# Gated attention over a context: the softmax cross-attention rebuilt per sequence, its keys and values projected ahead in the routing stage

### What is the reference?

```python
x = x + tanh(g_xattn[0]) * linear_attention(layernorm(x), ctx)        # no softmax
x = x + tanh(g_ffn[0])   * top1_experts(layernorm(x))                 # 8 experts, hidden 1024
x = x + tanh(g_xattn[1]) * head_attention(layernorm(x), ctx)          # the block rebuilt here
x = x + tanh(g_ffn[1])   * two_local_layers(layernorm(x))             # window attention + gated MLP

def head_attention(xq, xc):                       # 16 heads of 16
    q = layernorm(heads(xq @ Wq), ln_g, ln_b) * 4
    k, v = heads(xc @ Wkv)                        # keys and values from the context alone
    k = layernorm(k, ln_g, ln_b)
    p = softmax(q @ k.T)                          # 256 x 256 for each head and sequence
    return (p @ v) @ Wp + bp
```

### What does the change do?

Keys and values of all 8 sequences are projected, normed and put in their final layout once, in a stage that merges routing and experts; the context is loaded into the buffers of the third tile's expert weights, and that tile's weights are asked for when the last key projection is done. The cross-attention then runs per sequence, 4 steps of 4 heads each (32 steps in all). The queries and keys of a quad's heads lie on four groups of 32 partitions, and each score matmul takes one group of rows. The exponentials no longer give sums; the sums come from four more matmul groups against ones, and the product is divided per 128 x 256 chunk by a reciprocal on VectorE. Norms are taken token-major with bn_stats, and their scaling is on GpSimd. start_layers is gone: the cross-attention ends with its norm, and it loads the layers' weights at its start. The last layer transposes its result and writes it token-major, in one more slot of its loop.

```diff
--- before.py
+++ after.py
...
-def route(nc, io, sh):
+def route_and_experts(nc, io, sh):
...
+        ctx = [w1[U - 1][:].rearrange("p c n -> p (c n)"), w2[U - 1][:].rearrange("p c n -> p (c n)")]
...
+                for n in range(PAIRS):
+                    for c in range(C):
+                        sp.dma_start(ctx[c][:, n * W:(n + 1) * W], io["ctxT"][:, c, n * W:(n + 1) * W]).then_inc(ctx_in[n], 16)
+                sp.wait_ge(routed, 1)
...
                 sp.wait_ge(scattered, 16 * NT)
                 load_rows(0)
+                sp.wait_ge(k_ready.sem, k_ready.at(KVS - 1, 1))
                 load_weights(0, [2])
...
+                def project_values(n):
+                    if n % 2 == 0:
+                        pe.wait_ge(ctx_in[n // 2], 16 * C)
+                    pe.wait_ge(v_copied.sem, v_copied.at(n - 2, 1))
+                    for t in range(2):
+                        for c in range(C):
+                            mm = nc.tensor.matmul(ps_h[n % 2][:, t * D:(t + 1) * D], ctx[c][:, (2 * n + t) * P:(2 * n + t + 1) * P],
+                                                  wkv[:, c, D:2 * D], start=(c == 0), stop=(c == C - 1))
+                    mm.then_inc(v_ready.sem, 1)
+                def project_keys(n):
+                    pe.wait_ge(k_scaled.sem, k_scaled.at(n - 2, 1))
+                    for t in range(2):
+                        for c in range(C):
+                            mm = nc.tensor.matmul(ps_h[2 + n % 2][:, t * D:(t + 1) * D], ctx[c][:, (2 * n + t) * P:(2 * n + t + 1) * P],
+                                                  wkv[:, c, 0:D], start=(c == 0), stop=(c == C - 1))
+                    mm.then_inc(k_ready.sem, 1)
+                def turn_keys(n):
+                    pe.wait_ge(k_scaled.sem, k_scaled.at(n, 1))
+                    for t, copied in ((0, even_k), (1, odd_k)):
+                        pe.wait_ge(copied.sem, copied.at(n - 1, 1))
+                        for q in range(4):
+                            mm = nc.tensor.transpose(ps_y[t][:, q * P:(q + 1) * P], spaced[n % 2][:, t, q, :], ident)
+                        mm.then_inc(turned_k.sem, 1)
...
+                for n in range(KVS):
+                    project_values(n)
+                pe.wait_ge(centred, 1)
+                project_keys(0)
+                project_keys(1)
+                for n in range(KVS):
+                    turn_keys(n)
+                    if n + 2 < KVS:
+                        project_keys(n + 2)
+                pe.wait_ge(even_k.sem, even_k.at(KVS - 1, 1))
...
+                def copy_odd_keys(n):
+                    act.wait_ge(turned_k.sem, turned_k.at(2 * n + 1, 1))
+                    nc.scalar.activation(k_all[:, :, (2 * n + 1) * P:(2 * n + 2) * P], ps_y[1][:].rearrange("p (q t) -> p q t", q=4),
+                                         ACT.Identity, scale=cols[:, 0:1], bias=cols[:, 1:2]).then_inc(odd_k.sem, 1)
...
+                def scale_keys(n):
+                    dve.wait_ge(k_rstd.sem, k_rstd.at(n, 2))
+                    dve.wait_ge(turned_k.sem, turned_k.at(2 * n - 3, 1))
+                    nc.vector.tensor_tensor(spaced[n % 2].rearrange("p t q (j n) -> p (t q j) n", n=2 * D1)[:, :, 0:D1],
+                                            by_head(ps_h[2 + n % 2][:]), spread(rn[n % 2][:], D1, 2), ALU.mult).then_inc(k_scaled.sem, 1)
+                def sum_keys(n):
+                    dve.wait_ge(k_squared.sem, k_squared.at(n, 1))
+                    dve.wait_ge(k_rstd.sem, k_rstd.at(n - 1, 1))
+                    nc.vector.tensor_reduce(ss[:], by_head(sq[n % 2]), AX.X, ALU.add).then_inc(k_summed.sem, 1)
+                def copy_even_keys(n):
+                    dve.wait_ge(turned_k.sem, turned_k.at(2 * n, 1))
+                    nc.vector.tensor_scalar(k_all[:, :, 2 * n * P:(2 * n + 1) * P], ps_y[0][:].rearrange("p (q t) -> p q t", q=4),
+                                            cols[:, 0:1], cols[:, 1:2], ALU.mult, ALU.add).then_inc(even_k.sem, 1)
+                dve.wait_ge(head["in"], 80)
+                centre_heads(wkv[:, :, 0:D]).then_inc(centred, 1)
+                dve.wait_ge(cleared, 1)
+                sum_keys(0)
+                scale_keys(0)
+                sum_keys(1)
+                scale_keys(1)
+                for n in range(KVS):
+                    copy_even_keys(n)
+                    if n + 2 < KVS:
+                        sum_keys(n + 2)
+                        scale_keys(n + 2)
+                then(centre_heads(wq[:]))
...
+                def scores(g):
+                    unit, k = g // Q, g % Q
+                    if k == 0:
+                        pe.wait_ge(q_copied.sem, q_copied.at(unit, ST))
+                    pe.wait_ge(exp_done.sem, exp_done.at(g - 1, N))
+                    for u in range(2):
+                        for j in range(N):
+                            rows = slice(j * G, (j + 1) * G)
+                            mm = nc.tensor.matmul(ps_s[j][:, u * S:(u + 1) * S], qT[unit % 2][rows, k, u * P:(u + 1) * P],
+                                                  k_all[rows, k, unit * S:(unit + 1) * S], start=True, stop=True)
+                            if u:
+                                mm.then_inc(s_ready.sem, 1)
+                def turn_probs(g, j):
+                    pe.wait_ge(exp_done.sem, exp_done.at(g, j + 1))
+                    if j < 2:
+                        pe.wait_ge(last_copied.sem, last_copied.at(g - 1, j + 1))
+                    else:
+                        pe.wait_ge(first_copied.sem, first_copied.at(g, j - 1))
+                    for k in range(2):
+                        for u in range(2):
+                            mm = nc.tensor.transpose(ps_t[j % 2][:, k * S + u * P:k * S + (u + 1) * P],
+                                                     prob[j][:, u, k * P:(k + 1) * P], ident)
+                    mm.then_inc(t_ready.sem, 1)
+                def values(g):
+                    unit, c, odd = g // Q, g % Q // 2, g % 2
+                    if not odd:
+                        pe.wait_ge(o_done.sem, o_done.at(unit, 2 * c))
+                    pe.wait_ge(first_copied.sem, first_copied.at(g, 2))
+                    pe.wait_ge(last_copied.sem, last_copied.at(g, 2))
+                    for kind in range(2):
+                        for k in range(2):
+                            for j in range(N):
+                                of = ones[:, odd, :] if kind else v_all[:, ST * unit + k, N * c + j, odd, :]
+                                mm = nc.tensor.matmul(ps_o[j * G:(j + 1) * G, kind * S:(kind + 1) * S], of, probT[g % 2][j][:, k, :],
+                                                      start=(kind == 0 and odd == 0 and k == 0), stop=(odd == 1 and k == 1),
+                                                      skip_group_check=True)
+                    mm.then_inc(pv_ready.sem, 1)
...
+                    def tick(p):
+                        if is_step(g + p - 1):
+                            for j in range(3):
+                                turn_probs(g + p - 1, j)
+                        if is_step(g + p):
+                            scores(g + p)
+                        if is_step(g + p - 1):
+                            turn_probs(g + p - 1, 3)
+                        if p == 0 and is_unit(i + 1):
+                            turn_normed(i + 1)
+                        if p == 1 and is_unit(i - 1):
+                            output(i - 1)
+                        if p == 2 and is_unit(i + 1):
+                            turn_heads(i + 1, 0)
+                        if p == 3 and is_unit(i - 1):
+                            turn_out(i - 1)
+                        if is_step(g + p - 1):
+                            values(g + p - 1)
+                        if p == 0 and is_unit(i + 1):
+                            project(i + 1)
+                        if p == 1 and is_unit(i + 2):
+                            turn_x(i + 2)
+                        if p == 2 and is_unit(i + 1):
+                            turn_heads(i + 1, 1)
+                    for p in range(Q):
...
+                def exps(g, j):
+                    act.wait_ge(peaked.sem, peaked.at(g, j + 1))
+                    act.wait_ge(t_ready.sem, t_ready.at(g - 1, j + 1))
+                    for u in range(2):
+                        op = nc.scalar.activation(prob[j][:, u, :], ps_s[j][:, u * S:(u + 1) * S], ACT.Exp, bias=peak[j][:, u:u + 1])
+                    op.then_inc(exp_done.sem, 1)
+                def copy_last(g, j):
+                    act.wait_ge(t_ready.sem, t_ready.at(g, j + 1))
+                    act.wait_ge(pv_ready.sem, pv_ready.at(g - 2, 1))
+                    nc.scalar.copy(probT[g % 2][j][:].rearrange("p k q -> p (k q)"), ps_t[j % 2][:]).then_inc(last_copied.sem, 1)
...
+                    def tick(p):
+                        if is_step(g + p - 1):
+                            copy_last(g + p - 1, 2)
```

(160 more changed lines are left out.)

903 lines of the change are left out of this document (371 added, 532 removed).

### Where does the old version spend its time?

How to read it: one execution, slowest core, us unless ns; L and a number is a source line. 1 busy time by engine, 2 the same in 40 slices (tenths; PEclk the granted TensorE clock), 3 DMA queues, 4 the chain that set the end, 5 groups by cost and what they waited for, 6 DMA issues and landing times.

```text
span 1468.5 us, 22407 instructions
## 1 busy us (share of the span) xinstructions
PE 1329.4 (91%) x6946; PEld 913.4 (62%) x6946; DVE 654.6 (45%) x1606; ACT 722.1 (49%) x1972; POOL 434.5 (30%) x481
## 2 busy tenths in 40 slices
PE   7995299996799898999788999999999999999987
PEld 3552288885475665757245666766666666666665
DVE  1223001100485766748455545455545455555432
ACT  3331134342575849576345545555545555545542
POOL 0000400001062635526055333343333343433310
PEclk9997599998899999999989999999999999999999
DMA  3020779995000000000300000001001000000000
GB/s 126 15 96 0 261 269 326 315 312 192 18 16 15 14 0 29 0 1 1 131 1 1 1 1 1 1 1 44 1 15 39 20 1 8 8 8 8 8 8 15
DMA packets 57584, 85.50 MB, mean 58 GB/s; under 512 B 7404, under 2 KB 45504, under 8 KB 57504
## 3 DMA queue, kind: packets, MB, share of 16 engines
q1 hardware_dynamic: 54864, 77.30, 15.9%
q0 software_dynamic: 2640, 7.21, 1.4%
HBM read 74.27 MB, written 10.22 MB: 58 GB/s over the span
## 4 chain that ended last, share of the span: by engine, by line
PE 46%; issue 2%; POOL 1%; ACT 1%; DVE 1%; ACTq 0%; POOLq 0%; PEldq 0%; DVEq 0%
PE l_bank L1470 12%; PE l_bank L1426 11%; PE l_bank L1480 6%; PE l_bank L1447 4%; PE l_ps_o L1407 3%; PE l_ps_s L1382 3%; PE l_ps_t L1394 3%; PE l_ps_t L1439 2%; PE l_bank L1460 1%; PE l_bank L1454 1%; POOL l_R L1748 1%; POOL l_R L1761 0%; ACT l_prob L1599 0%; DVE x_all L1885 0%; POOL l_prob L1739 0%
## 5 line engine op out<-in xcount | busy, mean ns | idle before, releaser
L1739 POOL TENSOR_TENSOR l_prob<-l_prob,l_rsum 128x768 f32<-128x768 f32 x64 | 94.0, 1469 | 418.1 <-DVE l_rsum L1825 418.1
L1426 PE MATMUL l_bank<-wqkv,l_hT 128*128 128x512 f32 x384 | 190.5, 622 | 6.1 <-ACT l_hT L1586 6.1
L789 POOL TENSOR_TENSOR h_prob<-h_prob,h_rsum 128x512 f32<-128x512 f32 x128 | 132.8, 1041 | 179.2 <-DVE h_rsum L1088 178.3
L1470 PE MATMUL l_bank<-l_centred,w 128*128 128x256 f32 (+1 forms) x768 | 176.9, 382 | 1.4 <-ACT l_centred L1652 1.4
L1599 ACT ACTIVATE l_prob<-l_prob,l_peak 128x128 f32<-128x128 f32 (+1 forms) x256 | 114.2, 448 | 81.4 <-DVE l_peak L1818 81.3
L1470 PEld LDWEIGHTS l_bank<-l_centred,w 128*128 128x128 f32 (+1 forms) x768 | 131.8, 178 | 33.4 <-issue 9.8
L888 PE MATMUL h_ps_s<-h_kT,h_qT 128*128 128x256 f32 x512 | 136.0, 390 | 9.8 <-ACT h_kT L971 9.6
L1016 ACT ACTIVATE h_prob<-h_ps_s,h_peak 128x256 f32<-128x256 f32 x256 | 119.4, 476 | 49.6 <-DVE h_peak L1081 49.6
L1818 DVE CUSTOM_DVE_ANT_0 l_prob<-l_ps_s,l_mask 128x128 f32<-128x128 f32 (+1 forms) x256 | 76.0, 351 | 106.6 <-PE l_ps_s L1382 106.6
L1426 PEld LDWEIGHTS l_bank<-wqkv,l_hT 128*128 128x128 f32 x384 | 68.6, 194 | 74.7 <-issue 74.0
L888 PEld LDWEIGHTS h_ps_s<-h_kT,h_qT 128*128 128x128 f32 x512 | 88.7, 191 | 36.4 <-issue 19.2
(11 more groups left out here) (202 smaller groups left out, 2180.8 us busy)
## 6 DMA issues: line engine op xcount, KB each, us to landing
m_w<-W SPq DMA_DIRECT2D x46, 1024.0 KB, 7.7
wqkv<-F_wqkv SPq DMA_DIRECT2D x2, 1536.0 KB, 6.3
sorted_x<-a_zeros SPq DMA_DIRECT2D x1, 2944.0 KB, 11.6
m_b<-b SPq DMA_DIRECT2D x23, 128.0 KB, 9.1
m_xr<-sorted_x SPq DMA_DIRECT2D x23, 128.0 KB, 6.2
sorted_y<-m_y POOLq DMA_DIRECT2D x23, 128.0 KB, 6.3
w<-F_w SPq DMA_DIRECT2D x2, 1364.0 KB, 7.8
a_ctx<-ctxT SPq DMA_DIRECT2D x4, 512.0 KB, 4.3
```

The costliest lines, as they stand in the source:

```text
L789: nc.gpsimd.tensor_tensor(prob[s % PROBS][:], prob[s % PROBS][:], spread(rsum[:, s % PROBS, :], S, 2), ALU.mult).then_inc(prob_done.sem, 1)
L1426: mm = nc.tensor.matmul(ps("qkv"[n] + str(t), unit)[:], hT[:, c, t * P:(t + 1) * P], wqkv[:, c, n * INNER:(n + 1) * INNER], start=(c == 0) ...
L1470: mm = nc.tensor.matmul(to[0:m, n * S:(n + 1) * S], w1[:, c, start:start + m], centred[:, c, :], start=(c == 0), stop=(c == C - 1))
L1739: nc.gpsimd.tensor_tensor(blocks, blocks, spread(rsum[g % 2][:, :, 1:4], P, 3), ALU.mult).then_inc(prob_done.sem, 1)
```

### What were the times without the change?

| measure | value |
|---|---|
| measured time | 1469.56 us (1469.2 to 1469.93) |
| profiled execution: its own time, its span | 1470.17 us, 1468.5 us |
| TensorE matmul busy | 1329.4 us, 91% |
| TensorE weight load busy | 913.4 us, 62% |
| ScalarE busy | 722.1 us, 49% |
| VectorE busy | 654.6 us, 45% |
| GpSimd busy | 434.5 us, 30% |

### Faster or slower?

The edit saved 2.8% of the run time.

The changed kernel takes 1427.20 us, the median of four runs (1425.24 to 1432.88), beside 1469.74 us for the kernel before (1469.2 to 1470.37). The ratio is 0.9716, with a 95% interval from 0.9695 to 0.9737: faster by 42.5 us. The profiled execution took 1426.8 us and its span is 1424.8 us.

A forecast was written before the change was run, and what follows sets the result against it. Bound taken: a chain of engines within each barrier-parted stage. Cross-attention 319 us, a gain of 48; routing adds 20, the tail 4: 1469.6 - 48 + 20 + 4 = 1446 us, 8 times in 10 between 1410 and 1475.

The forecast's parts named there:

- the main term: Cross-attention scores: four groups of 32 rows overlap, four heads cost one's 1.06 us, some 100 us of TensorE go.
- the shorter fronts: Start of the cross-attention: about 14 us of its front go.
- the dropped norm stage: Norm stage behind the cross-attention: its 20 us go.
- the longer tail: End of the last layer: its longer tail costs 4 us.
- scores, maxima, exponentials and turns wait for one another: Cross-attention steps: single score banks make these wait, so a step takes 8.6 us where TensorE needs 7.5 us.
- 8.6 us a step: Cross-attention: time taken for each step of four heads, 32 x 8.6 = 275 us in all.
- the fill: Start of the cross-attention: 30 us to fill, on top of the 275 us of steps.
- the drain: End of the cross-attention: 14 us to drain, on top of the 275 us of steps.
- 7.5 us a step: Cross-attention: TensorE's need per four-head step, with scores, 16 transposes, values, sums, projections and turns.
- Routing: Routing before the experts: the key chain runs on beyond the scatter and delays the experts by some 20 us.
- The value projections: Routing: value projections fill TensorE's idle time there, with no work from 168 to 172 us.
- the time before: Kernel before: cross-attention from 356.00 us and the norm stage to about 723, 367 us together.

### Why was the prediction right?

The prediction said 1446 us, 1410 to 1475, faster with a chance of 0.82; the kernel took 1427.2 us, 0.9716 times the time before. The direction and the main term were right, and the gain was almost twice the 24 us forecast.

- **The main cause.** The score matmuls of four heads run side by side on four groups of 32 rows. The prediction took it from the value matmuls, which overlapped on groups of columns, that rows would overlap alike. They do: TensorE's time for scores fell from 136.0 to 39.5 us. With this alone undone, each score matmul over all 128 rows, the scores took 117.4 us and the kernel 1486.9 us, 59.7 us more than the changed kernel and 1.2% more than the kernel before (0.9 to 1.5%). So row tiling carries the gain; the shorter fronts, the moved projections and the dropped norm stage don't pay for the sums by matmul and the longer tail without it. What the shorter fronts and the dropped norm stage are worth by themselves was not run. The Trainium skill, "TensorE: Matmul & The Clock Gate", in its section "Measured speedup vs the span model", gives 3.07 times for four row tiles of 32 rows and 512 columns; here, at 256 columns, the two kernels that differ in this alone have 117.4 / 39.5 = 2.97, which agrees.
- **What a microsecond of TensorE is worth.** The prediction said that scores, maxima, exponentials and turns wait for one another, so that TensorE's work is not the whole step. Measured by the busy time of the changed groups, that seems to take a good part: 59.7 of 77.9 us show when the row tiling is undone (0.77), 26.8 of 37.3 when the key and value projections' share of TensorE is done again in the cross-attention (0.72), and 20.4 of 34.0 come back when the sums are left out (0.60). But groups overlap. From the experts to the local layers TensorE as a whole was busy 61.7 and 34.4 us longer and 30.2 us less in these three runs, and the stretch moved by 58.2, 29.9 and 20.7 us: 0.94, 0.87 and 0.68. So TensorE, with small waits, sets the pace of the changed kernel's steps: work added to it shows nearly whole. The waiting that the prediction spoke of appears when work is taken away: without the sums TensorE stood idle 9.5 us longer, behind VectorE's copy of the queries and GpSimd's scaling.
- **The waits that are left.** In the steps, from 410.7 to 660 us, TensorE is idle for 39.4 us, and the largest wait, 20.0 us, is for VectorE's copies that empty the banks of the transposes; 13 of these 20 us come in nine waits that each follow a reciprocal of 1756 ns on VectorE. The Trainium skill, "TensorEngine Tiling (Array Packing)", section "PSUM Bottleneck", says that tiling speeds up TensorE but not the emptying of its banks, which may then bound the work. This wait is no case of that: with the row tiling undone it came to 21.9 us.
- **The term that was mis-sized: 8.6 us a step.** It was 7.92 us (31 steps from 400.97 to 646.35 us), which in 32 steps is 22 us less; the fill took back 4.6 of them and the drain about 5. The prediction added the busy times of TensorE's groups to 7.5 us a step and put waits of 1.1 us on top. The waits were about right: from 410.7 to 660 us TensorE is busy 209.9 of 249.3 us, so a step has 6.7 us of work and 1.3 of waiting. The 7.5 were too many, since groups overlap: from the experts to the local layers TensorE's groups add up to 249.7 us while the engine is busy for 230.8. Each group's busy time is a union within that group only.
- **Filling and draining.** The fill, taken at 30 us from the last result of the experts to the first scores, was 400.97 - 366.35 = 34.6 us. TensorE was busy 9.2 of the 32 us from 368 to 400 us, and the granted clock stood at 0.50, the lower level of 1.2 GHz, from 370 to 410 us: the first 8 score matmuls took 2.09 us there against 1.15 us at the clock of 1.00. The drain, taken at 14 us, was 19: of the 307.0 us from the experts to the local layers, 34.6 are the fill and 32 x 7.92 = 253.4 the steps.
- **Routing.** Taken as 20 us later for the experts, it was 12.4 us between the two traces. The five traced executions with the merged routing have the experts' last result at 361.8 to 367.0 us, 7.9 to 13.1 later than the one trace before, so 20 was too much in any of them. The reason given was right: the chain of square, sum, logarithm, exponential, scaling, transposes and copies for the keys runs on beyond the scatter, and the experts' first transposes follow the last key copy by 0.44 us (185.88 against 173.83 us before). The value projections do lie in time in which TensorE had stood still. The expert stage itself is as long as it was: 366.35 - 185.88 = 180.5 us against 353.95 - 173.83 = 180.1.
- **The moved projections pay.** The key and value projections cost the routing 8 to 13 us; their share of TensorE's work done again in the cross-attention cost 26.8 us, without the squares, sums and scalings that would go with it.
- **The tail.** Taken as 4 us, it was 9.4 us. The transposes of the last layer's result make it: slots (turns of the layers' loop) of 43.98 us became 45.50 us, in which TensorE works 0.46 us longer and waits 1.06. VectorE's final sum stands waiting 4.61 us for the transposes, and GpSimd's product of the local attention, behind it, reaches TensorE late. With the transposes left out the slots take 43.98 us again, the local layers 743.0 us instead of 751.5, and the kernel 1416.8 us, 10.4 us less.

The misses add up to the 19 us between forecast and result: 17 us more gained in the cross-attention and 8 us less lost in the routing, against 5 us more lost in the local layers. Of the 17 us, 12 are the steps with fill and drain, forecast at 319 and measured at 307.0 us; the other 5 come from the time before, which the prediction took at 367 us and which is 372.4 between the same two events.

### What carries over to other kernels?

Where a contraction fills only 16 or 32 of 128 rows, give each head a group of rows of its own instead of zeros around it: the scores fell from 136.0 to 39.5 us, and it was this that decided between a gain of 2.8% and a loss of 1.2%. Don't price such a change by the busy time of one group, which counts overlap: here a microsecond of a group moved the end by 0.6 to 0.8 us, while a microsecond of TensorE as a whole moved it by 0.87 to 0.94 us when added and by 0.68 when taken away. Work that is free of data from the stage, as keys and values are here, belongs where TensorE stands still. Where an engine works in order, ask what stands behind each wait: four transposes of 0.66 us in all cost 1.5 us a slot here, because VectorE waited for them ahead of work that TensorE needed sooner.

### What did the runs show of the hardware?

- The reciprocal on VectorE takes 1756 ns for 128 x 256 elements, the product of the same size 425 ns. In the kernel before it took 157 ns on 128 x 2 elements, where its rate does not show.
- On GpSimd a TENSOR_SCALAR with two operations on 128 x 256 elements takes 1218 ns, about as long as a TENSOR_TENSOR on twice as many (1275 ns).
- The exponentials without sums follow one another more closely: in the step shown of the changed kernel (524.72 us), six of them span 2.33 us, 0.39 us each, while their own mean is 494 ns. In the kernel before each was followed by a 207 ns read of its sum.
- The experts' last result comes at 361.8 to 367.0 us in the five profiled executions with the merged routing, although nothing before it differs; a difference of 5 us between single executions of these kernels can't be read as an effect.
